# One-hots from places that TensorE lays along PSUM, and hat weights ahead of the records in the sort

## The diff under test

In the sort, ScalarE makes the hat weights of a pair before it copies the pair's two records, where it copied the records first. In the stage of the one-hots, the rows of places by destination are no longer turned on TensorE, stored in DRAM and loaded back broadcast over the partitions; for each tile TensorE multiplies a broadcast column of places with the identity, which lays the 128 places along PSUM on every partition. ScalarE makes 32 of the 50 tiles by destination from that (Abs of the difference, then Relu of one less it), VectorE the other 18 by comparison, in five pieces; VectorE makes all 50 tiles by source (before: 38 of them, ScalarE 12), against an iota kept in PSUM.

```diff
@@ -157,7 +157,6 @@
             return nc.dram_tensor(name, shape, dt).ap()
 
         self.records = dram("records_by_block", [DUMP + EPAD, 4], F32)
-        self.rows = dram("dst_lane_rows", [TT, P], BF16)
         self.to_edge = dram("onehot_of_dst", [NB, P, TC * P // 2], BF16)
         self.to_node = dram("onehot_of_src", [NB, P, TC * P // 2], BF16)
         self.basis = dram("basis_table", [P, TILES * 8], F32)
...
@@ -701,9 +700,10 @@
                 hats(0, True)
                 for first, end, dense in ((1, DENSE_PAIRS, True), (DENSE_PAIRS, GROUPS // 2, False)):
                     with act.Fori(first, end) as i:
+                        act.wait_ge(s["hats_ready"], i)
+                        hats(i, dense)
                         for slot in range(2):
                             record(i, slot, 2 * i + slot)
-                        hats(i, dense)
 
             @block.vector
             def _(dve):
@@ -857,29 +857,39 @@
...
-    lane = room(2 * TC, BF16).rearrange("p (a t) -> p a t", a=2)
+    lane = room(2 * 2 * TC, BF16).rearrange("p (a f t) -> p a f t", a=2, f=2)
...
-    lanes = room(2 * TC * P, BF16).rearrange("p (a n) -> p a n", a=2)
-    to_edge_flat = room(2 * TC * P, FP8)
-    to_edge = to_edge_flat.rearrange("p (a n) -> p a n", a=2)
-    rows = to_edge_flat.bitcast(BF16)[:, 0:NB * P]
+    to_edge = room(2 * TC * P, FP8).rearrange("p (a n) -> p a n", a=2)
     to_node = room(2 * TC * P, FP8).rearrange("p (a n) -> p a n", a=2)
-    lane_of = record.rearrange("p (b t) f -> p b t f", b=NB)
-    BY_DVE = 38
-    far = room((TC - BY_DVE) * P, BF16)
-
     dense_row = room(2 * J * FIELDS).rearrange("p (a n) -> p a n", a=2)
-
-    with semaphores(nc, "onehots", "rows0 rows1 index_ready pool_passed loaded chain turned copied rows_stored made_edge made_node summed taken "
-                                   "lanes0 lanes1 stored0 stored1 made_last far_made act_passed sums_turned sums_copied "
-                                   "sums_stored lane_copied dve_passed pe_passed sp_passed") as s:
+    BY_ACT = 32
+    UNIT = 8
+    UNITS = BY_ACT // UNIT
+    far = room(UNITS * UNIT * P, BF16).rearrange("p (a n) -> p a n", a=UNITS)
+    PIECES = [range(t, min(t + 4, TC)) for t in range(BY_ACT, TC, 4)]
+    N = len(PIECES)
+    iota = mem.ps[:, 6, 0:P]
+
+    def act_lanes(j):
+        return mem.ps[:, 2 * (j % 2):2 * (j % 2) + 2, :].rearrange("p a n -> p (a n)")
...
-                sp.wait_ge(s["copied"], 13)
-                sp.dma_start(mem.rows.rearrange("(b t) e -> t b e", t=TC),
-                             rows[0:TC, :].rearrange("t (b e) -> t b e", e=P)).then_inc(s["rows_stored"], 16)
-                sp.wait_ge(s["rows_stored"], 16)
-
-                def load(slot, b):
-                    sp.dma_start(lanes[:, slot, :], mem.rows.rearrange("(b t) e -> b (t e)", t=TC)[bass.ds(b, 1), :]
-                                 .to_broadcast([P, TC * P])).then_inc(s[f"lanes{slot}"], 16)
 
                 def store(slot, b):
-                    sp.wait_ge(s["made_edge"], b + 1)
+                    sp.wait_ge(s["made_dve"], N * (b + 1))
+                    sp.sem_inc(s["sp_passed"], 1)
+                    sp.wait_ge(s["made_act"], UNITS * (b + 1))
                     sp.sem_inc(s["sp_passed"], 1)
                     sp.dma_start(mem.to_edge[bass.ds(b, 1), :, :].rearrange("b p n -> p (b n)"),
                                  to_edge[:, slot, :].bitcast(BF16)).then_inc(s[f"stored{slot}"], 16)
                     sp.wait_ge(s["made_node"], b + 1)
-                    sp.wait_ge(s["made_last"], b + 1)
                     sp.sem_inc(s["sp_passed"], 1)
                     sp.dma_start(mem.to_node[bass.ds(b, 1), :, :].rearrange("b p n -> p (b n)"),
                                  to_node[:, slot, :].bitcast(BF16)).then_inc(s[f"stored{slot}"], 16)
 
-                load(0, 0)
-                load(1, 1)
-                with sp.Fori(0, (NB - 1) // 2 - 1) as i:
+                with sp.Fori(0, (NB - 1) // 2) as i:
                     for slot in range(2):
                         store(slot, 2 * i + slot)
-                        load(slot, 2 * i + slot + 2)
-                store(0, NB - 3)
-                load(0, NB - 1)
-                store(1, NB - 2)
                 store(0, NB - 1)
                 sp.wait_ge(s["sums_copied"], 1)
                 sp.dma_start(mem.sum_table.rearrange("(a p) -> a p", p=P), sums[0:NB, :]).then_inc(s["sums_stored"], 16)
...
-                for b in range(NB):
-                    bank, col = divmod(b * P, BANK)
-                    if b >= 16 and b % 4 == 0:
-                        pe.wait_ge(s["copied"], b // 4 - 3)
-                    last = nc.tensor.matmul(mem.ps[0:TC, bank % 4, col:col + P], lane_of[:, b, :, 1], mem.ident[:, :],
-                                            start=True, stop=True)
-                    if b % 4 == 3 or b == NB - 1:
-                        last.then_inc(s["turned"], 1)
...
 
+            @block.tensor
+            def _(pe):
+                def spread(out, slot, tiles):
+                    for at, t in enumerate(tiles):
+                        last = nc.tensor.matmul(out[:, at * P:(at + 1) * P],
+                                                lane[:, slot, 1, t:t + 1].to_broadcast([P, P]), mem.ident_b[:, :],
+                                                start=True, stop=True)
+                    return last
+
+                def for_act(slot, b, j):
+                    n = UNITS * b + j - 1
+                    if not isinstance(n, int) or n > 0:
+                        pe.wait_ge(s["far_made"], n)
+                    pe.sem_inc(s["pe_passed"], 1)
+                    spread(act_lanes(j), slot, range(j * UNIT, (j + 1) * UNIT)).then_inc(s["spread_act"], 1)
+
+                def for_dve(slot, b, j):
+                    n = N * b + j - 1
+                    if not isinstance(n, int) or n > 0:
+                        pe.wait_ge(s["made_dve"], n)
+                    pe.sem_inc(s["pe_passed"], 1)
+                    spread(mem.ps[:, 4 + (slot + j) % 2, :], slot, PIECES[j]).then_inc(s["spread_dve"], 1)
+
+                def total(slot, b):
+                    pe.wait_ge(s["made_node"], b + 1)
+                    pe.wait_ge(s["taken"], b + 1)
+                    pe.sem_inc(s["pe_passed"], 1)
+                    for t in range(TC):
+                        last = nc.tensor.matmul(mem.ps[:, 7, 0:3], to_node[:, slot, t * P:(t + 1) * P],
+                                                w[:, slot, t, :], start=(t == 0), stop=(t == TC - 1))
+                    last.then_inc(s["summed"], 1)
+
+                def chunk(slot, b):
+                    pe.wait_ge(s["lane_copied"], b + 1)
+                    for_act(slot, b, 0)
+                    for_dve(slot, b, 0)
+                    for_dve(slot, b, 1)
+                    for_act(slot, b, 1)
+                    if not isinstance(b, int) or b:
+                        total(1 - slot, b - 1)
+                    for j in range(2, N):
+                        for_dve(slot, b, j)
+                        if j < UNITS:
+                            for_act(slot, b, j)
+
+                chunk(0, 0)
+                with pe.Fori(0, (NB - 1) // 2) as i:
+                    chunk(1, 2 * i + 1)
+                    chunk(0, 2 * i + 2)
+                total(0, NB - 1)
+                pe.wait_ge(s["taken"], NB + 1)
+                nc.tensor.matmul(mem.ps[0:NB, 7, 0:P], mem.block_sum[:, :], mem.ident[:, :],
+                                 start=True, stop=True).then_inc(s["sums_turned"], 1)
+
             @block.scalar
             def _(act):
-                for n in range(13):
-                    act.wait_ge(s["turned"], n + 1)
-                    cols = BANK if n < 12 else P
-                    nc.scalar.activation(rows[0:TC, n * BANK:n * BANK + cols], mem.ps[0:TC, n % 4, 0:cols],
-                                         ACT.Copy).then_inc(s["copied"], 1)
-
-                def make_last(slot, b):
-                    act.wait_ge(s["lane_copied"], b + 1)
-                    if not isinstance(b, int) or b:
-                        act.wait_ge(s["made_last"], b)
-                    act.sem_inc(s["act_passed"], 1)
-                    for t in range(BY_DVE, TC):
-                        at = (t - BY_DVE) * P
-                        last = nc.scalar.activation(far[:, at:at + P], mem.iota_b[:, :], ACT.Abs,
-                                                    bias=lane[:, slot, t:t + 1], scale=-1.0)
-                    last.then_inc(s["far_made"], 1)
-                    act.wait_ge(s["far_made"], b + 1)
-                    act.sem_inc(s["act_passed"], 1)
-                    nc.scalar.activation(to_node[:, slot, BY_DVE * P:], far, ACT.Relu, bias=mem.ones[:, 0:1], saturate=False,
-                                         scale=-1.0).then_inc(s["made_last"], 1)
-
                 def load_dense(i, slot, g):
                     if i is not None:
```

(171 more changed lines are left out.)

## What the kernel has to compute

```python
x = layernorm(x + L0(x, edge_weight, src, dst, 3))   # 3 times: segment_sum(w * X[dst], src)
x = layernorm(x + L1(x, [src, dst], edge_attr_3))    # 3 spline convolutions, hat weights of edge_attr
x = layernorm(x + L2(x, edge_weight, [src, dst]))    # segment_sum(w * (x[dst] - x[src]), src)
x = layernorm(x + L3(x, [src, dst]))                 # segment_sum(x[dst], src)
```

## Where the time went without the edit

| | before |
|---|---|
| median of 3 | 11109.95 us (11100.29 to 11111.99) |
| profiled execution, its own time | 11102.69 us |
| span of the profile | 11101.0 us |
| TensorE matmuls busy | 6776.1 us (61%) |
| VectorE busy | 6525.0 us (59%) |
| ScalarE busy | 2911.9 us (26%) |
| GpSimd busy | 6455.4 us (58%) |
| scatters of the sort, first and last start | 130.9 and 2587.9 us (1616 of them) |
| scatters of the dense list, first and last start | 2626.7 and 3674.9 us (512 of them) |
| TensorE granted clock, 2610 to 3490 us | 0.51 of full speed |

### One profiled run, no edit

The page is one execution under the profiler, slowest core; times in us unless marked ns, Lnnn a source line. Parts: engine busy times, 40 slices in busy tenths (PEclk is TensorE's granted clock), DMA queues, the critical chain, the costliest instruction groups (busy, mean ns, idle before and its releaser), DMA issues. The chain is left out here.

```text
span 11101.0 us, 276399 instructions
## 1 busy us (share of the span) xinstructions
PE 6776.1 (61%) x98084; PEld 5874.5 (53%) x98084; DVE 6525.0 (59%) x12918; ACT 2911.9 (26%) x6601; POOL 6455.4 (58%) x6504
## 2 busy tenths in 40 slices
PE   3444444442000008887888886788887788887777
PEld 1222222221000008887877776678786688876677
DVE  5554444445552596666566664566664566664766
ACT  0111111112221355554222221122221122221444
POOL 3556666666887105554566666466666466665444
PEclk7666555555555559998899998799998799998888
DMA  3000000004553587666233331233331233331565
GB/s 79 8 8 9 9 9 9 9 9 138 190 196 116 210 291 245 229 231 208 86 95 92 92 96 47 75 98 100 100 98 48 75 100 101 100 99 43 196 208 201
DMA packets 597195, 1208.74 MB, mean 109 GB/s; under 512 B 233524, under 2 KB 439653, under 8 KB 588646
## 3 DMA queue, kind: packets, MB, share of 16 engines
q1 hardware_dynamic: 413626, 1136.15, 30.6%
q0 software_dynamic: 174080, 63.69, 3.8%
q10 hardware_dynamic: 9216, 5.77, 0.2%
HBM read 971.73 MB, written 233.40 MB: 109 GB/s over the span
## 5 line engine op out<-in xcount | busy, mean ns | idle before, releaser
L1743 POOL DMA_INDIRECT arena<-node_table,index_slots x3312 | 3129.9, 945 | 1884.2 <-issue 1002.8
L606 POOL DMA_INDIRECT records_by_block<-arena x1616 | 1547.3, 957 | 1013.4 <-issue 910.0
L1225 POOL TENSOR_TENSOR arena<-arena 128x416 f32<-128x416 f32 x980 | 926.4, 945 | 1418.6 <-ACT arena L1321 1418.1
L1284 PE MATMUL ps<-x_parts,arena 128*128 128x32 bf16 x36015 | 1054.4, 177 | 668.6 <-DVE x_parts L1371 637.9
L1284 PEld LDWEIGHTS ps<-x_parts,arena 128*128 128x128 fp8e4 x36015 | 989.5, 96 | 693.0 <-issue 688.9
L1802 PE MATMUL ps<-x_parts,nodes 128*128 128x96 bf16 x18522 | 980.5, 220 | 595.1 <-issue 344.1
L1802 PEld LDWEIGHTS ps<-x_parts,nodes 128*128 128x128 fp8e4 x18522 | 944.8, 106 | 642.0 <-issue 634.8
L1810 PE MATMUL ps<-arena 128*128 128x256 f32 x5292 | 1257.3, 390 | 0.0
L1821 PE MATMUL ps<-arena 128*128 128x160 f32 x6624 | 1023.8, 309 | 122.9 <-DVE arena L2014 121.2
L1810 PEld LDWEIGHTS ps<-arena 128*128 128x128 f32 x5292 | 1000.0, 195 | 122.4
L2030 DVE TENSOR_TENSOR arena<-arena,ps 32x12 f32 x1656 | 256.5, 155 | 1361.4 <-DVE arena L2030 1152.8
(11 more groups left out here) (289 smaller groups left out, 10953.9 us busy)
## 6 DMA issues: line engine op xcount, KB each, us to landing
nodes<-dense_onehots SPq DMA_DIRECT2D x378, 784.0 KB
arena<-onehot_of_dst SPq DMA_DIRECT2D x245, 800.0 KB, 6.3
arena<-onehot_of_src SPq DMA_DIRECT2D x245, 800.0 KB, 4.4
dense_onehots<-nodes SPq DMA_DIRECT2D x63, 1568.0 KB, 6.2
arena<-dst_lane_rows SPq DMA_DIRECT2D x49, 1600.0 KB, 8.9
arena<-node_table,index_slots POOLq DMA_INDIRECT x3312
onehot_of_dst<-arena SPq DMA_DIRECT2D x49, 800.0 KB, 10.5
onehot_of_src<-arena SPq DMA_DIRECT2D x49, 800.0 KB, 4.0
```

Source lines behind the costliest of these rows:

```text
L606: nc.gpsimd.indirect_dma_start(mem.records, bass.IndirectOffsetOnAxis(q.place[:, slot, j:j + 1], 0), q.slot[:, slot, j, :], None).then_inc ...
L1225: nc.gpsimd.tensor_tensor(rest[:, ring, 0:n, :], msg[:, ring, 0:n, :], parts[:, ring, 0:n, 0:C], ALU.subtract).then_inc(s["rest_made"], 1)
L1284: last = nc.tensor.matmul(mem.ps[:, ring, n * C:(n + 1) * C], to_edge[:, slot, t, :], value, start=(part == 0), stop=(part == 2))
L1743: nc.gpsimd.indirect_dma_start(stage[:, slot, j, :], None, table, bass.IndirectOffsetOnAxis(mem.index[:, slot, j:j + 1], 0)).then_inc(s[f" ...
```

## Forecast, written ahead of the run

The sort was taken as bound by a GpSimd–VectorE loop, the one-hot chunks by VectorE and loads of lanes, then GpSimd's tail. 11,105 − 345 (sort) − 240 (one-hots) = 10,520 us, range 10,410 to 10,670.

## Measured

The kernel now needs 6.0% less time.

| | before | after |
|---|---|---|
| median | 11110.97 us (11100.29 to 11115.33, 4 runs) | 10445.7 us (10440.99 to 10448.52, 4 runs) |
| span of the profile | 11101.0 us | 10439.3 us |
| last product of the hats in the sort, start | 2571.6 us | 2182.2 us |
| last scatter of the sort, start | 2587.9 us | 2210.2 us |
| load of the sorted records, issued | 2595.2 us | 2217.5 us |

The ratio of the times is 0.9402 (95% interval 0.9386 to 0.9418), 665 us less. The two spans differ by 661.7 us, and the whole of it lies ahead of the next stage: 377.7 us up to the load of the sorted records and 285 us between it and the next stage. What follows takes 7418 us in the one trace and 7419 us in the other.

What follows compares the result with a forecast made beforehand.

Steps and rivals of the forecast that it cites:

- The later pair: Sort: with the hats ahead, 69 later pairs bound by GpSimd at about 20.6 us, 3.1 us less each, 215 us.
- The dense pairs: Sort: 31 dense pairs lose most of 4.9 us each, down to VectorE's own 21 us, 130 us in all.
- VectorE and the loads of lanes: One-hots before the change: these two share the time of a chunk, about 17.4 us.
- The new chunk: One-hots after the change: 12.8 us a chunk from VectorE and TensorE work, saving 49 × 4.6 = 225 us.
- VectorE's wait for its pieces: One-hots: last pieces queue behind TensorE's sum of weights, costing VectorE 2 to 2.5 us a chunk.
- The feared spreads of 0.2 or 0.4 us: One-hots: at 0.2 us each, chunk 15 us; above 0.4, 25 us, with unclosed sort scatters 11,450 us; slower: 0.02.
- full clock: One-hots: TensorE's spreads at full clock would bring the chunk near 11 us, 90 us more gain.
- which the prediction put at nothing: End of the one-hots: the tail of 16 or 17 groups that GpSimd issues alone stays, no gain.

## Review

### Why the time came out within the range, and which step was wrong

The kernel went from 11111 to 10446 us, where 10520 us was forecast, in a range of 10410 to 10670. The direction and the size were right; one of the two mechanisms was not.

**The sort: mechanism right, size too small.** The prediction said that VectorE idled for hat weights that stood behind a record, and that without this GpSimd's scatters would set the later pairs and VectorE's own work the dense ones. The trace after shows that: no wait before the products, and a mean of 20.32 us instead of 23.74 over the 69 later pairs, 20.93 us instead of 25.93 over the 31 dense ones. With this reordering alone in the kernel of before, the time fell by 379 us; 345 us were forecast. Two terms were put too small. The later pair was put at 20.6 us: 69 × 3.42 us is 236 us and not 215. The dense pairs were to lose most of 4.9 us and lost 5.0 us each: 31 × 5.0 = 155 us, not 130. About 12 us came off again at the end, where the last scatter starts 28 us behind the last product and not 16.

**The one-hots: the cause of the old chunk was wrong.** The old stage makes one chunk of one-hots, 100 tiles, every 17.4 us, and the prediction said that VectorE and the loads of lanes (the rows of places, broadcast to all partitions) shared that time. In fact GpSimd set it. Its scatters of the dense list run beside the chunks, and nearly every one of VectorE's long comparisons, two a chunk and reading SBUF alone, held one scatter until it was through: 3.85 and 4.83 us in the chunk looked at, instead of 0.96. That made a group of eight scatters 17.5 us where it takes 10.83 us undisturbed, and ScalarE, which loads the rows of the next group only after an earlier one has landed and makes tiles in between, passed that pace on to the chunk. Two runs show it. With the changed kernel's iota put back from PSUM into SBUF, one operand of one comparison, a scatter took 7.59 us beside a comparison that was as fast as before (6.82 us against 6.81), the chunk went from 12.10 to 16.67 us and the time from 10446 to 10673 us. With the old one-hots kept whole, behind the reordered sort, and only their iota moved to PSUM, the scatters beside the comparison by source took their 0.96 us again, the chunk went from 17.37 to 13.68 us, and the time fell by 187 us, out of the 282 us that the whole new one-hots bring.

The Trainium skill, SBUF — State Buffer, section "Who interferes with whom", says that VectorE and GpSimd share a pair of ports, that a VectorE instruction with two inputs in SBUF contends with a GpSimd instruction that reads SBUF, and that one with at most one such input, outside the modes that use both pairs, does not. The traces agree, if the scatter counts as such a GpSimd instruction: it reads its places from SBUF, and took 7.59 us beside the comparison with both inputs in SBUF, 0.96 us beside the same one with its iota in PSUM. The old comparison by destination has one tensor input, in SBUF, and held scatters too; it covered 6400 columns in 3.55 us where the other takes 6.8 us, so it ran in a faster mode, but that this was one that uses both pairs is not shown here.

**Why the number still came out near.** The new chunk was worked out from VectorE and TensorE alone, at 12.8 us, and took 12.10. That sum holds only because GpSimd is free of the comparisons in the changed kernel, which the prediction had no reason for: this part is luck. The same sum would have given 12.8 us with the iota in SBUF as well, where the chip took 16.67 us, and over 48 chunks that is 186 us more. Its single terms were close: the comparison by source 6.81 us (6.9 forecast), the five pieces 3.4 us (3), a spread 2.93 us over 26 of them or 0.11 us (0.12), VectorE's wait for its pieces 1.75 us (2 to 2.5). (A spread is the product that lays one tile's places along PSUM.) The prediction put that wait down to the sum of the weights, which stands ahead of the last spreads on TensorE. With 2 of its 50 products left, VectorE's wait and the chunk each fell by 0.67 us; so the spreads cause the rest of the wait. The feared spreads of 0.2 or 0.4 us did not come, nor did full clock: on average 0.62 was granted in the chunks, 0.51 before.

**The account of the one-hots.** From the load of the records to the first comparison by source, 47.4 us became 35.7: 12 us. The chunks gave 48 × 5.27 = 253 us. Of these the iota in PSUM alone is worth 48 × 3.69 = 177 us, as measured in the old one-hots, and the rest goes with the new way of making the tiles by destination, whose comparison reads PSUM too and holds no scatter. From the last comparison to the next stage 206.9 us became 186.3: 20 us, which the prediction put at nothing. Together 285 us, where 240 us were forecast.

The main cause of the measured 665 us is thus a pair of releases of GpSimd's scatters: in the sort they no longer wait for places that waited for hats (379 us with that reordering alone), and in the one-hots VectorE's comparison by source no longer holds them (187 us with the iota's place alone; about 95 us more came with the rest of the change). How those last 95 us divide between the freed comparison by destination and the work saved on loads was not run apart.

### What to carry to other kernels

Before a stage's period is put down to the engine that works most in it, look at the side job that runs beside it: if its instructions come back to back and some last several times their usual length, it may be the pacer, and the engine whose instructions end just ahead of the long ones is the suspect; moving one operand tells. Where GpSimd has a stream of indirect DMAs on the path, put one operand of a long VectorE comparison of two tensors in PSUM; here it cost one small copy and was worth some 190 to 230 us. In an engine's queue, work whose inputs are ready belongs ahead of work that waits for another engine to land something.

### What the runs showed of the hardware

A comparison of two tensors over 6400 columns on VectorE takes the same 6.8 us with its iota in SBUF or in PSUM, and 4864 columns take 5.22 us either way, so that moving the operand was free for VectorE here. The hold is whole: a scatter issued 0.06 us after the comparison ended 0.83 us behind it (2493.35 + 7.59 against 2493.29 + 6.82), close to the 0.96 us it takes alone. All 47 scatters held in that run ended 0.82 to 0.85 us behind the comparison. TensorE laid 128 columns of bf16 with a broadcast column as weights in 2.93/26 = 0.11 us each, in a stretch whose granted clock was 0.50, the level of 1.2 GHz.
